# Scatter marks by ScalarE in two passes from turned relative numbers, in place of VectorE's comparison and a copy

## The chip, the core and the metric

The kernel runs on one core of a Trainium2 chip. The core has TensorE (PE, matrix products into PSUM), VectorE (DVE), ScalarE (ACT), GpSimd (POOL) and SyncE (SP), each with its own instruction stream; semaphores order them. The metric is the device time of one execution in microseconds, the median of several runs.

## The reference

Two graph layers over N = 6250 nodes with 128 features and E = 100000 edges, whose `dst` is sorted and whose `src` is not. What matters here is the first layer, attention over edges:

```
h = relu(layernorm(x)); Wh = h @ W
score = Wh[src] @ a1 + W_r_h_i_r @ a2 + Wh[dst] @ a3     # the middle term depends on src and edge type
edge_e = exp(-leaky_relu(score))
h_local = segment_sum(edge_e * Wh[dst], src) / segment_sum(edge_e, src)
```

Its result goes through elu and is added to x; the second layer makes eight messages per node and sums them by `dst`.

## The kernel before

Edges come sorted by `dst`, but the sums are by `src`. So the kernel sorts in between. It computes a table of 49 windows of 128 nodes (Wh, the third score term, and per relation the src scores), kept in SBUF as three bf16 parts that add up to f32. Then comes the **scatter stage**: for every edge, in `dst` order, it takes the table's row of its `dst` and writes it, with an indirect DMA, to the edge's place in `src` order in `rows_d` in HBM. After it, or beside it, runs the **sums stage**: rows are read back in `src` order, scored, weighted and summed into `acc`. Later stages make messages and sum them; they are not touched here.

The scatter stage has 104 groups n = 4i + j (TURNS_A = 26 turns i of HA = 4), each of GA = 8 chunks of 128 edges. One chunk lies in one window of `dst`. A group goes through the engines so:

- SyncE loads eight pieces of edge records into `rec_a` (L575).
- VectorE, `mark_records`: `rel_a`, the `dst` of each edge relative to its chunk's window (L1072, 128x8); `one_a` = (iota == rel), a 128x1024 bf16 matrix of marks, one row per edge (L1074); then `q_a` and `m_a` (L1077, L1078), which push edges outside the window out of bounds; a wait on `a_sent` until the indirect DMAs of the group four before have landed; `rows_a`'s source and type (L1080) and the indices `idx_a` (L1081).
- TensorE, `turn_marks`: eight transposes into bank 0 (L1603), so that the node is on the partition.
- ScalarE, `copy_marks`: bank 0 to `oneT_a` in SBUF (L1361).
- TensorE, `pick_rows`: marks times table, 8 chunks x 3 parts (a helper, L1507); ScalarE, `copy_rows`: into `rows_a` (L1370).
- GpSimd: waits for `a_idx` and `a_copied`, then issues eight indirect DMAs (L750).

`rows_a` and `idx_a` have four slots, `rel_a`, `one_a` and `oneT_a` two.

The order on each engine is written out by hand. Groups 0 to 46 run alone or beside the sorting work; the last 57 or so run beside the sums stage (BOTH = 15 turns), where the program order of each engine is fixed as one scatter group for every two groups of the sums. A sums group on VectorE is: add the sums (L1187), the comparison of its own marks (L1151, 128x768 bf16), cap (L1177), score (L1162 to L1170). On ScalarE: weight, an Exp (L1433), copy of turned marks (L1417), relative numbers (L1408), weighing (L1425). On TensorE: turn (L1668), src scores, weighted sums, and then the scatter's picking in even steps and its turning in odd steps. When GpSimd has issued the last indirect DMA it makes the marks of the remaining sums groups (L763) in VectorE's place.

Of the kernel before, what the change touches and what calls it, by code (L numbers as in the profile page):

```python
# [5 lines left out]
ALU = mybir.AluOpType  # L6
ACT = mybir.ActivationFunctionType
ENG = mybir.EngineType
F32 = mybir.dt.float32
BF16 = mybir.dt.bfloat16  # L10
F16 = mybir.dt.float16
I32 = mybir.dt.int32
ds = bass.ds

P = 128
# [11 lines left out]
F_DST, F_POS, F_SRC, F_TYPE, F_MSG, NF = 0, 1, 2, 3, 4, 5  # L27
# [16 lines left out]
GA, HA = 8, 4  # L44
# [4 lines left out]
ALONE = -(-(-(-EDGES[0] // P) + NW) // (HA * GA))  # L49
BOTH = TURNS_A - ALONE  # L50
# [8 lines left out]
QB, GB, HB, HO, KT = 2, 3, 8, 4, 8  # L59
# [37 lines left out]
def build(nc, x, src, dst, t100, t8, emb, w1, b1, w2, b2, c_r, W, W_r, a, w8, bias, out):  # L97
    with ExitStack() as ctx:
        def sb(name, shape, dt=F32):
            return ctx.enter_context(nc.sbuf_tensor(name, shape, dt))  # L100

        def sem(name):
            return ctx.enter_context(nc.semaphore(name))
# [4 lines left out]
        bank = [ctx.enter_context(nc.psum_tensor(f"bank{i}", [P, 512], F32)) for i in range(8)]  # L108
# [12 lines left out]
        iota_p = sb("iota_p", [P, 1])  # L121
        iota_cb = sb("iota_cb", [P, P], BF16)
        ident = sb("ident", [P, P])
        identb = sb("identb", [P, P], BF16)
        before = sb("before", [P, P])
        ones = sb("ones", [P, P])
# [66 lines left out]
        tab_w = {"d": sb("tab_w_d", [P, P * KD]), "s": sb("tab_w_s", [P, ENTRIES_S])}  # L193
# [52 lines left out]


        rec_a = sb("rec_a", [P, HA, GA, NF])
        rel_a = sb("rel_a", [P, 2, GA])
        q_a = sb("q_a", [P, 2, GA])  # L250
        m_a = sb("m_a", [P, 2, GA])
        idx_a = sb("idx_a", [P, HA, GA], I32)
# [5 lines left out]
        def ring_of(n, h):  # L258
            at = sum(SIZES[:n])
            return work[:, at:at + SIZES[n]].bitcast(BF16).rearrange("p (h s e) -> p h s e", h=h, e=P)  # L260

        one_b, oneT_b, one_a, oneT_a = ring_of(0, HO), ring_of(1, 2), ring_of(2, 2), ring_of(3, 2)
        w8_sb = work[:, 0:R8 * P].rearrange("p (r n) -> p r n", n=P)

        hidT = work[:, 0:HK * R].rearrange("p (k r) -> p k r", k=HK)
# [109 lines left out]
        low = sem("low")  # L375
        a_rec = [sem(f"a_rec{h}") for h in range(HA)]
        a_idx = sem("a_idx")
        a_one = sem("a_one")
        a_turned = sem("a_turned")
        a_oneT = sem("a_oneT")  # L380
        a_got = [sem(f"a_got{b}") for b in range(BANKS_A)]
# [60 lines left out]
        def cols_of(t):  # L442
            return slice(COL[t], COL[t] + LEN[t])
# [7 lines left out]
        def since(eng, s, value):  # L451

            if not isinstance(value, int) or value > 0:
                eng.wait_ge(s, value)
# [10 lines left out]
        class Chain:  # L465
# [5 lines left out]
            def link(self, ins):  # L471
                ins.then_inc(self.s, 1)
                self.k += 1
                self.eng.wait_ge(self.s, self.n + self.k)
# [335 lines left out]
        def _(dve):  # L810
            v = nc.vector
            steps = Chain(dve, vstep)
            link = steps.link
# [37 lines left out]
            for t in range(PARTS):  # L851
                c = slice(COL[t], COL[t] + LEN[t] - 1)
# [50 lines left out]
            for t in range(PARTS):  # L903
                link(v.tensor_scalar(below[:, t, :], iota_c[0:EP, 0:NW], edge_h[:, 2 * t + 1:2 * t + 2], None, ALU.is_gt))
                last = v.scalar_tensor_tensor(sel[:, t, :], iota_c[0:EP, 0:NW], edge_h[:, 2 * t:2 * t + 1], below[:, t, :],
                                              ALU.is_gt, ALU.subtract)
# [37 lines left out]
            with dve.Fori(0, NW // HR) as i:  # L944
                steps.turn(i, 1, 0)
                for t in range(HR):
                    last = v.bn_stats(stats[:, ds(i * HR + t, 1), :].rearrange("p o s -> p (o s)"),
                                      xs[:, ds(i * HR + t, 1), :].rearrange("p o d -> p (o d)"))
# [119 lines left out]
            def mark_records(i, j):  # L1068

                p, n = j % 2, i * HA + j  # L1070
                dve.wait_ge(a_rec[j], 16 * GA * (i + 1))
                link(v.tensor_tensor(rel_a[:, p, :], rec_a[:, j, :, F_DST], tab_w["d"][:, ds(n * GA, GA)], ALU.subtract))  # L1072
                since(dve, a_turned, n - 1)
                v.tensor_tensor(one_a[:, p, :, :], iota_cb[:, :].unsqueeze(1).to_broadcast([P, GA, P]),  # L1074
                                rel_a[:, p, :].unsqueeze(2).to_broadcast([P, GA, P]), ALU.is_equal).then_inc(a_one, 1)

                link(v.scalar_tensor_tensor(q_a[:, p, :], rel_a[:, p, :], -127.0, rel_a[:, p, :], ALU.add, ALU.mult))  # L1077
                link(v.tensor_scalar(m_a[:, p, :], q_a[:, p, :], 0.0, OUT, ALU.is_gt, ALU.mult))  # L1078
                since(dve, a_sent[j], 16 * GA * i)
                v.tensor_copy(rows_a[:, j, :, C_SRC:ROW], rec_a[:, j, :, F_SRC:F_TYPE + 1])  # L1080
                v.tensor_tensor(idx_a[:, j, :], m_a[:, p, :], rec_a[:, j, :, F_POS], ALU.add).then_inc(a_idx, 1)  # L1081

            def mark_turn(i):
                steps.turn(i, 3 * HA, 7)
                for j in range(HA):
                    mark_records(i, j)

            def sums_table(t):
                make_table(1 + t, tot[f"s{t}"], TAIL, KS[t], KD + sum(KS[:t]), NW, -P, EDGES[t], ROWS[t])

            steps.turn(0, 3 * HA, 7)
            mark_records(0, 0)
            numbers(1, rec_y)
            marks(1, range(0, 10))
# [98 lines left out]
            def steps_of(i, ks=range(KT), beside=True):  # L1193

                records = beside and not (isinstance(i, int) and not 0 <= i < BOTH - 1)
                steps.turn(i, 4 * KT + (3 * HA if records else 0), 1 if beside else BOTH + 1)
                for k in ks:
                    for d, make in ((ADD, add_sums), (MARK, one_hot), (CAP, cap), (0, score)):
                        to, slot = i + (k + d) // KT, (k + d) % KT
                        if isinstance(i, int):  # L1200
                            due = 0 <= to * KT + slot < (BESIDE if make is one_hot else SUMS)
                        else:
                            due = beside or make is not one_hot
                        if due:
                            make(to, slot)
                    if records and k % 2 == 0:
                        mark_records(ALONE + 1 + i, k // 2)
# [99 lines left out]
        def _(act):  # L1307
            s = nc.scalar
# [44 lines left out]
            act.wait_ge(recs_out, 16)  # L1353
            act.wait_ge(first_out, 16)

            def copy_marks(i, j):

                p, n = j % 2, i * HA + j
                act.wait_ge(a_turned, n + 1)
                since(act, a_got[BANKS_A - 1], n - 1)  # L1360
                s.copy(oneT_a[:, p, :, :].rearrange("p j e -> p (j e)"), bank[0][:, :].bitcast(BF16)[:, 0:GA * P]).then_inc(a_oneT, 1)  # L1361

            def copy_rows(i, j):

# [47 lines left out]
            def copy_one_hot(i, k):  # L1412

                g = i * KT + k
                act.wait_ge(b_turned, g + 1)
                since(act, b_got[1], g - 1)
                s.copy(oneT_b[:, k % 2, :, :].rearrange("p j e -> p (j e)"), bank[4][:, :].bitcast(BF16)[:, 0:CB * P]).then_inc(b_oneT, 1)  # L1417
# [10 lines left out]
            def weight(i, k):  # L1428

                p, g = k % 2, i * KT + k  # L1430
                act.wait_ge(b_lr, g + 1)
                since(act, b_cap, g - 1)
                s.activation(wg_b[:, p, :], lr_b[:, p, :], ACT.Exp, scale=-1.0).then_inc(b_wg, 1)  # L1433

            def steps_of(i, ks=range(KT), beside=True):

                def valid(d, k):
                    return not isinstance(i, int) or 0 <= i * KT + k + d < SUMS

                def records(j):  # L1440
                    return beside and not (isinstance(i, int) and not (0 <= i < BOTH - 1 or i == BOTH - 1 and j == 0))

                for k in ks:
                    j = AHEAD + k // 2
                    if k % 2 == 0 and records(k // 2) and not (isinstance(i, int) and i == 0 and k == 0):
                        copy_marks(ALONE + i + j // HA, j % HA)
                    if valid(CAP, k):
                        weight(i + (k + CAP) // KT, (k + CAP) % KT)
                    if valid(TURN, k):
                        copy_one_hot(i + (k + TURN) // KT, (k + TURN) % KT)  # L1450
                    if valid(NEAR, k):
                        relative(i + (k + NEAR) // KT, (k + NEAR) % KT, beside)
                    if valid(CAP, k):
                        weigh(i + (k + CAP) // KT, (k + CAP) % KT)
                    if k % 2 and records(k // 2):
                        copy_rows(ALONE + i + j // HA, j % HA)
# [46 lines left out]
        def _(pe):  # L1503
            t_ = nc.tensor

            def mm(o, l, r, start=True, stop=True):
                return t_.matmul(o, l, r, start=start, stop=stop)  # L1507
# [14 lines left out]
            for t in range(PARTS):  # L1522
                at = 0 if t < 2 else LEN[1]
                last = mm(bank[min(1 + t, 2)][0:NW, at:at + LEN[t]], sel[:, t, :], low_dst[:, cols_of(t)])
# [72 lines left out]
            def turn_marks(i, j):  # L1597

                n = i * HA + j
                pe.wait_ge(a_one, n + 1)  # L1600
                since(pe, a_oneT, n)
                for c in range(GA):
                    last = t_.transpose(bank[0][:, :].bitcast(BF16)[:, c * P:(c + 1) * P], one_a[:, j % 2, c, :], identb[:, :])  # L1603
                last.then_inc(a_turned, 1)

            def pick_rows(i, j):
# [182 lines left out]
```

## Time and profile before

| | us |
|---|---|
| median of 3 runs | 2736.56 |
| lowest, highest | 2733.67, 2737.91 |
| profiled execution | 2734.13 |
| its span, first to last instruction | 2732.3 |
| busy: PE 65%, DVE 62%, ACT 35%, POOL 72% | 1787.6, 1685.8, 955.0, 1968.3 |

The scatter stage's indirect DMAs run from 135.8 to 1306.4 us of the span. A line of the profile gives the source line, the engine, the operation, the tiles written and read, the count, the busy time with the mean of one in ns, and the idle time of the engine just ahead of these instructions with what ended it; "issue" is idle time that nothing in the profile explains. The engines wait for each other, so a long wait on one that isn't the bound costs nothing.

### The profile page before, as it was taken

Reading aid. Unit: us, or ns where it says so; the run is one execution under the profiler, and the core shown is the slowest. Engines: PE = TensorE matmul, PEld = TensorE weight load, DVE = VectorE, ACT = ScalarE, POOL = GpSimd, SP = SyncE. Lnnn points to the kernel's source line nnn. Section 1 sums busy time; section 2 is a strip of 40 time slices with the busy share of each in tenths; the row PEclk is TensorE's granted clock in tenths of the full one; section 3 lists DMA queues with packets and bytes.
Section 4 is the critical chain, followed back from the end, with each engine's and each line's share of the span. In section 5 each row is a group of like instructions: output and inputs, shape, how many; then the busy total and the mean of one; then the engine's idle time right before and its main releaser. Section 6 shows DMA issues by size and latency. Waiting matters only on the chain.

```text
span 2732.3 us, 62766 instructions
## 1 busy us (share of the span) xinstructions
PE 1787.6 (65%) x13921; PEld 1491.5 (55%) x13922; DVE 1685.8 (62%) x6702; ACT 955.0 (35%) x2685; POOL 1968.3 (72%) x2127
## 2 busy tenths in 40 slices
PE   2777654438888888888788577555555555555554
PEld 2555433327777777667677433555555555555554
DVE  6754451118777777777677675556565565565654
ACT  1622212217767777677788675000000000000000
POOL 0777777777777777777899611777777777777774
PEclk8865656559999999999999888777777777777766
DMA  3022222225444444443333345222222222222225
GB/s 88 20 57 66 52 63 53 54 68 133 115 114 116 117 117 112 112 123 104 88 107 105 91 182 212 55 55 54 55 55 54 55 54 54 55 55 54 55 54 80
DMA packets 397064, 226.26 MB, mean 83 GB/s; under 512 B 276854, under 2 KB 362896, under 8 KB 396970
## 3 DMA queue, kind: packets, MB, share of 16 engines
q1 hardware_dynamic: 344490, 119.28, 18.9%
q0 software_dynamic: 52480, 105.88, 14.1%
q8 instruction: 39, 0.64, 0.1%
q14 instruction: 55, 0.45, 0.1%
HBM read 140.75 MB, written 87.57 MB: 84 GB/s over the span
## 4 chain that ended last, share of the span: by engine, by line
PE 27%; issue 23%; DVE 19%; POOL 14%; DMA 6%; DVEq 4%; ACT 4%; SPq 2%; ACTq 0%; POOLq 0%
PE bank L1507 26%; POOL rows_d L750 12%; DMA rows_d<-area,idx_a 5%; DVE xs L1289 5%; DVE onehots L1162 4%; DVE area L1187 3%; ACT onehots L1425 3%; DVE onehots L1281 3%; DVEq L420 2%; POOL work L763 1%; DVEq L1187 1%; DVE cap_b L1177 1%; DVE sc_b L1168 1%; SPq L575 1%; PE bank L1668 1%
## 5 line engine op out<-in xcount | busy, mean ns | idle before, releaser
L750 POOL DMA_INDIRECT rows_d<-area,idx_a x832 | 917.3, 1103 | 261.8 <-issue 251.7
L801 POOL DMA_INDIRECT area<-msg_d,rec_c x808 | 763.8, 945 | 355.5 <-issue 348.2
L1507 PE MATMUL bank<-area,onehots 128*128 128x128 f32 x3232 | 574.5, 355 | 460.1 <-DVE onehots L1281 232.2
L1507 PEld LDWEIGHTS bank<-area,onehots 128*128 128x128 f32 x3232 | 545.8, 265 | 489.4 <-issue 485.3
L1507 PE MATMUL bank<-table,work 128*128 x5736 | 564.8, 229 | 35.2 <-issue 30.4
L1507 PEld LDWEIGHTS bank<-table,work 128*128 128x128 bf16 x5736 | 435.0, 99 | 160.5 <-issue 63.2
L1289 DVE TENSOR_TENSOR xs<-xs,bank 128x256 f32 x808 | 338.0, 418 | 225.7 <-PE bank L1507 109.9
L1425 ACT ACTIVATE onehots<-work,cap_b 128x128 f32<-128x128 bf16 x1080 | 334.8, 392 | 103.9 <-DVE cap_b L1177 98.6
L1507 PE MATMUL bank<-xs,onehots 128*128 128x130 f32 x2160 | 296.3, 289 | 101.0 <-DVE area L1187 100.4
L1281 DVE TENSOR_SCALAR onehots<-table,rel_c 128x256 f32<-128x256 f32 x808 | 248.5, 368 | 145.8 <-PE bank L1507 140.0
L1507 PEld LDWEIGHTS bank<-xs,onehots 128*128 128x128 f32 x2160 | 265.7, 197 | 117.1 <-issue 96.8
L1162 DVE SCALAR_TENSOR_TENSOR onehots<-iota_c,xs,bank 128x100 bf16<-128x100 f32 x1080 | 271.4, 312 | 14.8 <-PE bank L1507 13.6
L1187 DVE TENSOR_TENSOR area<-area,bank 128x130 f32 x540 | 157.0, 291 | 159.4 <-issue 92.9
L763 POOL TENSOR_SCALAR work<-iota_cb,rel_b 128x128 bf16<-128x128 bf16 x360 | 209.2, 601 | 19.7 <-issue 11.9
L1361 ACT COPY work<-bank 128x1024 bf16<-128x1024 bf16 x104 | 105.5, 1014 | 283.9 <-PE bank L1603 276.6
L1080 DVE COPY area<-rec_a 128x16 f32<-128x16 f32 x104 | 22.3, 214 | 293.2 <-DMA rows_d<-area,idx_a 290.8
L1603 PE MATMUL bank<-identb,work 128*128 128x128 bf16 x832 | 82.5, 259 | 182.6 <-DVE work L1074 175.2
L1417 ACT COPY work<-bank 128x768 bf16<-128x768 bf16 x180 | 143.7, 798 | 121.3 <-PE bank L1668 120.5
L1603 PEld LDWEIGHTS bank<-identb,work 128*128 128x128 bf16 x832 | 66.5, 117 | 192.0 <-DVE work L1074 165.2
L1370 ACT COPY area<-bank 128x387 f32<-128x387 f32 (+1 forms) x312 | 125.0, 440 | 74.6 <-PE bank L1507 52.7
L1074 DVE TENSOR_TENSOR work<-iota_cb,rel_a 128x1024 bf16<-128x1024 bf16 x104 | 127.4, 1225 | 5.4 <-DVE rel_a L1072 0.2
L1408 ACT ACTIVATE rel_b<-xs,tab_w_s 128x2 f32<-128x2 f32 x540 | 121.4, 294 | 16.5 <-DMA xs<-rows_d 16.5
(217 smaller groups left out, 1589.1 us busy)
## 6 DMA issues: line engine op xcount, KB each, us to landing
xs<-rows_d SPq DMA_DIRECT2D x540, 132.0 KB
msg_d<-area SPq DMA_DIRECT2D x49, 512.0 KB, 2.6
rec_a<-rec_d SPq DMA_DIRECT2D x832, 2.5 KB
rows_d<-area,idx_a POOLq DMA_INDIRECT x832
rec_c<-rec_d SPq DMA_DIRECT2D x808, 2.5 KB
area<-msg_d,rec_c POOLq DMA_INDIRECT x808
out_x<-xs SPq DMA_DIRECT2D x1, 3072.0 KB
xs<-in_x SPq DMA_DIRECT2D x6, 448.0 KB, 6.4
```

Of the source, the lines that this page charges most:

```text
L750: nc.gpsimd.indirect_dma_start(out=rows_d[0:E + (PARTS - 1) * TAIL, :], out_offset=bass.IndirectOffsetOnAxis(ap=idx_a[:, j, c:c + 1], axis=0),
L763: last = nc.gpsimd.tensor_scalar(one_b[:, k % HO, c, :], iota_cb[:, :], rel_b[:, k % 2, c // QB, c % QB:c % QB + 1], None, ALU.is_equal)
L801: nc.gpsimd.indirect_dma_start(out=msg_c[:, g, j, :], out_offset=None, in_=msg_d[:, :], in_offset=bass.IndirectOffsetOnAxis(ap=rec_c[:, g, ...
L1074: v.tensor_tensor(one_a[:, p, :, :], iota_cb[:, :].unsqueeze(1).to_broadcast([P, GA, P]), rel_a[:, p, :].unsqueeze(2).to_broadcast([P, GA, ...
L1162: last = v.scalar_tensor_tensor(junk_b[:, c, :], iota_c[:, 0:R], rows_b[:, k, c // QB, c % QB, C_TYPE:ROW], bank[5 + c // GB][:, (c % GB) ...
L1187: add = v.tensor_tensor(here, here, bank[7][:, b * ACC:(b + 1) * ACC], ALU.add)
L1281: last = v.tensor_scalar(one_c[:, g % (HC // 2), j, :], wide[:, :], rel_c[:, g, j:j + 1], None, ALU.is_equal)
L1289: link(v.tensor_tensor(here, here, bank[2 * g + j // 2][:, j % 2 * WIDE:(j % 2 + 1) * WIDE], ALU.add))
L1417: s.copy(oneT_b[:, k % 2, :, :].rearrange("p j e -> p (j e)"), bank[4][:, :].bitcast(BF16)[:, 0:CB * P]).then_inc(b_oneT, 1)
L1425: last = s.activation(onew_b[:, p, c, :], one_b[:, k % HO, c, :], ACT.Copy, scale=cap_b[:, p, c:c + 1])
L1507: return t_.matmul(o, l, r, start=start, stop=stop)
L1603: last = t_.transpose(bank[0][:, :].bitcast(BF16)[:, c * P:(c + 1) * P], one_a[:, j % 2, c, :], identb[:, :])
```

## The change

`rel_a` becomes bf16 and L1074 is gone. TensorE transposes `rel_a` itself: the source of each transpose is one column of `rel_a` read 128 times, so that bank 0 holds, on every partition p, the relative number of edge e in column e. ScalarE then makes `dist_a` = |p - rel| (Abs, with the partition's number as bias and scale -1) and, in a second pass, `oneT_a` = relu(1 - dist), which is 1 where the number is p and 0 elsewhere. `dist_a` takes the memory of `one_a`. TensorE's next turn waits for the first pass. In the sums stage the second pass stands behind the copy of the sums' turned marks.

```
-        rel_a = sb("rel_a", [P, 2, GA])
+        rel_a = sb("rel_a", [P, 2, GA], BF16)
...
                 dve.wait_ge(a_rec[j], 16 * GA * (i + 1))
-                link(v.tensor_tensor(rel_a[:, p, :], rec_a[:, j, :, F_DST], tab_w["d"][:, ds(n * GA, GA)], ALU.subtract))
                 since(dve, a_turned, n - 1)
-                v.tensor_tensor(one_a[:, p, :, :], iota_cb[:, :].unsqueeze(1).to_broadcast([P, GA, P]),
-                                rel_a[:, p, :].unsqueeze(2).to_broadcast([P, GA, P]), ALU.is_equal).then_inc(a_one, 1)
-
+                v.tensor_tensor(rel_a[:, p, :], rec_a[:, j, :, F_DST], tab_w["d"][:, ds(n * GA, GA)],
+                                ALU.subtract).then_inc(a_rel, 1)
+                dve.wait_ge(a_rel, n + 1)
...
-            def copy_marks(i, j):
+            def distances(i, j):
 
                 p, n = j % 2, i * HA + j
                 act.wait_ge(a_turned, n + 1)
+                s.activation(dist_a[:, p, :, :].rearrange("p j e -> p (j e)"), bank[0][:, :].bitcast(BF16)[:, 0:GA * P],
+                             ACT.Abs, bias=iota_p[:, 0:1], scale=-1.0).then_inc(a_dist, 1)
+
+            def make_marks(i, j):
+
+                p, n = j % 2, i * HA + j
+                act.wait_ge(a_dist, n + 1)
                 since(act, a_got[BANKS_A - 1], n - 1)
-                s.copy(oneT_a[:, p, :, :].rearrange("p j e -> p (j e)"), bank[0][:, :].bitcast(BF16)[:, 0:GA * P]).then_inc(a_oneT, 1)
+                s.activation(oneT_a[:, p, :, :].rearrange("p j e -> p (j e)"), dist_a[:, p, :, :].rearrange("p j e -> p (j e)"),
+                             ACT.Relu, bias=ones[:, 0:1], scale=-1.0).then_inc(a_oneT, 1)
+
+            def copy_marks(i, j):
+
+                distances(i, j)
+                make_marks(i, j)
...
                     if k % 2 == 0 and records(k // 2) and not (isinstance(i, int) and i == 0 and k == 0):
-                        copy_marks(ALONE + i + j // HA, j % HA)
+                        distances(ALONE + i + j // HA, j % HA)
                     if valid(CAP, k):
                         weight(i + (k + CAP) // KT, (k + CAP) % KT)
                     if valid(TURN, k):
                         copy_one_hot(i + (k + TURN) // KT, (k + TURN) % KT)
+                    if k % 2 == 0 and records(k // 2) and not (isinstance(i, int) and i == 0 and k == 0):
+                        make_marks(ALONE + i + j // HA, j % HA)
...
                 n = i * HA + j
-                pe.wait_ge(a_one, n + 1)
-                since(pe, a_oneT, n)
+                pe.wait_ge(a_rel, n + 1)
+                since(pe, a_dist, n)
                 for c in range(GA):
-                    last = t_.transpose(bank[0][:, :].bitcast(BF16)[:, c * P:(c + 1) * P], one_a[:, j % 2, c, :], identb[:, :])
+                    last = t_.transpose(bank[0][:, :].bitcast(BF16)[:, c * P:(c + 1) * P],
+                                        rel_a[:, j % 2, c:c + 1].to_broadcast([P, P]), identb[:, :])
```

## Rows read from the trace of the kernel before

**Rows 1.** Groups of instructions over the whole span; idle time ahead of them, by releaser.
```profile
L750 POOL DMA_INDIRECT rows_d<-area,idx_a x832 | 917.3, 1103 | 261.8 <-issue 251.7 <-ACT area L1370 9.2 <-DVE idx_a L1081 0.6
...
L1361 ACT COPY work<-bank 128x1024 bf16<-128x1024 bf16 x104 | 105.5, 1014 | 283.9 <-PE bank L1603 276.6 <-issue 7.1
...
L1074 DVE TENSOR_TENSOR work<-iota_cb,rel_a 128x1024 bf16<-128x1024 bf16 x104 | 127.4, 1225 | 5.4 <-DVE rel_a L1072 0.2
```

**Rows 2.** Stretch, length, busy PE, PEld, DVE, ACT, POOL; granted clock; DMA share; GB/s.
```profile
700.00:1270.00 570.00, 474.28 (x5038) 404.21 (x5037) 445.63 (x2132) 407.97 (x1261) 452.63 (x386) 0.97 0.44 115
```

**Rows 3.** The same view for L750 alone, before and after 600 us; POOL busy.
```profile
135.00:600.00 465.00, 357.29 (x351) 0.59 0.24 57
600.00:1310.00 710.00, 560.05 (x481) 0.96 0.44 115
```

**Rows 4.** Timeline of one period, 826 to 837 us, VectorE and GpSimd: start, duration, instruction.
```profile
826.57 0.17 DVE L1080 COPY area<-rec_a 128x16 f32<-128x16 f32 x1 [0.78 <-DMA rows_d<-area,idx_a]
...
828.62 0.95 DVE L1151 TENSOR_TENSOR work<-iota_cb,rel_b 128x768 bf16<-128x768 bf16 x1
...
833.15 0.96 DVE L1151 TENSOR_TENSOR work<-iota_cb,rel_b 128x768 bf16<-128x768 bf16 x1
833.27 1.68 POOL L750 DMA_INDIRECT rows_d<-area,idx_a  x1 [0.30 <-issue]
...
836.25 1.23 DVE L1074 TENSOR_TENSOR work<-iota_cb,rel_a 128x1024 bf16<-128x1024 bf16 x1
836.53 1.79 POOL L750 DMA_INDIRECT rows_d<-area,idx_a  x1 [0.30 <-issue]
```

**Rows 5.** Timeline, first and last of the 56 L1074 after 600 us.
```profile
619.72 1.22 DVE L1074 TENSOR_TENSOR work<-iota_cb,rel_a 128x1024 bf16<-128x1024 bf16 x1
620.14 1.65 POOL L750 DMA_INDIRECT rows_d<-area,idx_a  x1 [0.30 <-issue]
...
1260.76 1.22 DVE L1074 TENSOR_TENSOR work<-iota_cb,rel_a 128x1024 bf16<-128x1024 bf16 x1
1261.05 1.78 POOL L750 DMA_INDIRECT rows_d<-area,idx_a  x1 [0.30 <-issue]
```

**Rows 6.** Timeline, two L1074 before 600 us and the L750 beside each.
```profile
488.87 0.97 POOL L750 DMA_INDIRECT rows_d<-area,idx_a  x1 [0.30 <-issue]
489.00 1.22 DVE L1074 TENSOR_TENSOR work<-iota_cb,rel_a 128x1024 bf16<-128x1024 bf16 x1
...
520.33 1.23 DVE L1074 TENSOR_TENSOR work<-iota_cb,rel_a 128x1024 bf16<-128x1024 bf16 x1
520.89 1.50 POOL L750 DMA_INDIRECT rows_d<-area,idx_a  x1 [0.30 <-issue]
```

**Rows 7.** Waits from 700 to 1270 us: total, times, longest.
```profile
PE bank L1507 <- DVE area L1187: 82.7, 92, 2.1
ACT onehots L1425 <- DVE cap_b L1177: 80.6, 46, 3.2
ACT work L1417 <- PE bank L1668: 76.1, 48, 1.9
...
DVE area L1080 <- DMA rows_d<-area,idx_a: 25.9, 35, 2.0
```

**Rows 8.** Busy VectorE by stretch: L1074 alone, then L1151 alone.
```profile
600.00:1310.00 710.00, 68.58 (x56) 0.96 0.44 115
...
600.00:1310.00 710.00, 114.46 (x120) 0.96 0.44 115
```

**Rows 9.** Groups of ScalarE's instructions by shape, whole span.
```profile
L1408 ACT ACTIVATE rel_b<-xs,tab_w_s 128x2 f32<-128x2 f32 x540 | 121.4, 294 | 16.5 <-DMA xs<-rows_d 16.5
...
L1491 ACT ACTIVATE area<-area 128x1024 f32<-128x1024 f32 x49 | 51.8, 1056 | 18.4 <-DVE area L1257 18.4
...
L1433 ACT ACTIVATE wg_b<-lr_b 128x6 f32<-128x6 f32 x180 | 38.0, 211 | 5.3 <-DVE lr_b L1170 1.7
...
L1433 ACT ACT_TABLE_LOAD x1 | 1.3, 1283 | 0.0
```

**Rows 10.** Timeline of TensorE, 832 to 836 us: the first 13 products of a picking.
```profile
834.79 1.38 PE L1507 MATMUL bank<-table,work 128*128 x13
```

**Rows 11.** Timeline of TensorE where the scatter stage has ended.
```profile
1309.96 0.82 PE L1668 MATMUL bank<-identb,work 128*128 128x128 bf16 x6 [11.93 <-POOL work L763]
```

More of the change, by code:

```diff
@@ L260, in ring_of @@
             return work[:, at:at + SIZES[n]].bitcast(BF16).rearrange("p (h s e) -> p h s e", h=h, e=P)
-        one_b, oneT_b, one_a, oneT_a = ring_of(0, HO), ring_of(1, 2), ring_of(2, 2), ring_of(3, 2)
+        one_b, oneT_b, dist_a, oneT_a = ring_of(0, HO), ring_of(1, 2), ring_of(2, 2), ring_of(3, 2)
         w8_sb = work[:, 0:R8 * P].rearrange("p (r n) -> p r n", n=P)
@@ L377, in build @@
         a_idx = sem("a_idx")
-        a_one = sem("a_one")
+        a_rel = sem("a_rel")
+        a_dist = sem("a_dist")
         a_turned = sem("a_turned")
@@ L1083, in mark_turn @@
             def mark_turn(i):
-                steps.turn(i, 3 * HA, 7)
+                steps.turn(i, 2 * HA, 7)
                 for j in range(HA):
@@ L1089, in sums_table @@
                 make_table(1 + t, tot[f"s{t}"], TAIL, KS[t], KD + sum(KS[:t]), NW, -P, EDGES[t], ROWS[t])
-            steps.turn(0, 3 * HA, 7)
+            steps.turn(0, 2 * HA, 7)
             mark_records(0, 0)
@@ L1195, in steps_of @@
                 records = beside and not (isinstance(i, int) and not 0 <= i < BOTH - 1)
-                steps.turn(i, 4 * KT + (3 * HA if records else 0), 1 if beside else BOTH + 1)
+                steps.turn(i, 4 * KT + (2 * HA if records else 0), 1 if beside else BOTH + 1)
                 for k in ks:
```

## The prediction

> **What bounds the kernel now.** I read the profile in this order: the costliest groups, the engines' busy time by stretch, the idle time before GpSimd's instructions, then the timeline of single periods. The first view names the pieces of the scatter stage: 832 indirect DMAs issued by GpSimd (L750), 104 comparisons of VectorE that make the marks (L1074), and 104 copies of ScalarE that bring the turned marks back (L1361) [rows 1]. A group of the stage has eight of the first and one of each other.
>
> From 700 to 1270 us, where the scatter runs beside the weighted sums, TensorE is busy for 83%, VectorE 78%, ScalarE 72% and GpSimd 79% of the time [rows 2]. Busy shares don't tell here who sets the pace; the idle time does. Of the 261.8 us that GpSimd is idle ahead of an L750, 251.7 is "issue", 0.303 us each over 832, and only 9.2 is for ScalarE's copies and 0.6 for VectorE's indices [rows 1]. So from its first indirect DMA to its last GpSimd has the next one ready; the 0.30 us is its own turn-around. The stage is 832 times (duration + 0.303 us), and another engine's gain is worth nothing unless GpSimd's duration shrinks.
>
> Does it? An undisturbed L750 takes 0.97 us [rows 6]. The mean is 357.29/351 = 1.018 us before 600 us and 560.05/481 = 1.164 after [rows 3]. At 0.972 each the two stretches would be 341.2 and 467.5 us, so 16.1 and 92.5 us are excess. The timeline shows its source. The L750 of 836.53 started 0.28 us after a mark comparison (L1074, 836.25 to 837.48) and took 1.79 us, 0.82 too much; the L750 of 833.27 started 0.12 us after the other two-input comparison of VectorE (L1151, to 834.10) and took 1.68, 0.71 too much [rows 4]. Before 600 us, one that started 0.56 us after L1074 took 1.50, and one of 488.87, started 0.13 us before L1074, took its 0.97 [rows 6]. All four fit one rule: an L750 that starts while such a comparison runs is held until some 0.13 us before the comparison's end, and one already started isn't. So VectorE's comparison is a cost on GpSimd's path, though VectorE isn't the bound.
>
> VectorE is close behind. In this stretch of 386/8 = 48.2 groups of 11.81 us [rows 2] it waits 25.9 us for landings [rows 7], 0.54 per group: its own period is 11.27.
>
> **Part 1: the comparison L1074 goes.** VectorE is freed of 1.225 us per group [rows 1], 127 us in all, none of it directly on the path. GpSimd is freed of what L1074 holds. There are 56 of them after 600 us [rows 8]. I followed them in the timeline: from the first (an L750 of 1.65 us) to the last (1.78) nearly all sit some 0.3 us ahead of an L750 [rows 5]; 56 x 0.81 = 46 us. Bounds: 0, if something else lengthens those issues, and 92.5 us. Before 600 us the other 48 meet an L750 at chance offsets, some for half a microsecond, most for nothing [rows 6]; of the 16.1 us there I take 14. Bounds: 0 and 16.
>
> **Part 2: L1151 stays, and its phase changes.** The rest of the excess, 92.5 - 46 = 46 us over 120 of them [rows 8], is 0.39 us each, 0.78 per group. This is the unknown of the sum. VectorE is tied to GpSimd once a group: L1080 waits for the last DMA of the group four before, and the two L1151 follow it by some 2.05 and 6.6 us (826.57, 828.62, 833.15 [rows 4]). With L1074 gone VectorE waits in nearly every group, so they fall at about the same places of GpSimd's period of 1.275 us. In the period of rows 4, where it waited, the second cost 0.71. By the rule above one comparison costs at most 0.95 - 0.13 = 0.82 and at chance offsets 0.82 x 0.82 / 2 / 1.275 = 0.26. Bounds per group: 0 and 1.64; I take 0.7, one that is caught and one that mostly isn't, so 56 x 0.08 = 4 us gained. Ends: 44 us gained, 48 lost.
>
> **Part 3: ScalarE makes two passes.** L1361 (1.014 us [rows 1]) becomes Abs from PSUM and Relu from SBUF, both over 128x1024. Nearest rows: an ACTIVATE of 1024 from SBUF takes 1.056 us; one with a bias in SBUF shows 294 ns for 2 elements against 211 for 6 without [rows 9]. Each pass lies between 1.01 and 1.14 us; I take 1.1, which adds 1.2 us per group. ScalarE is busy 407.97/48.2 = 8.5 us of 11.8 [rows 2] and becomes 9.7; it is covered by its wait for VectorE's cap, 80.6/48.2 = 1.7 us per group, and another of 1.6 for TensorE's turns [rows 7]. The Relu stands behind the copy L1417, so the marks reach TensorE later. Its row picking started at 834.79 behind the sums, without a wait for them [rows 10]. L1361 would end near 833.5, L1417 (0.80) near 834.4, the Relu near 835.4: picking is 0.6 us late. TensorE is busy 474.28/48.2 = 9.8 us and waits 82.7/48.2 = 1.7 us per group for VectorE's sums (L1187) [rows 2, 7]. VectorE comes 1.2 us sooner, so the 0.6 stays inside a wait. Behind TensorE and ScalarE, copied rows wait for GpSimd anyway. Cost: 0. With that cover gone it is up to 1.2 us x 56 = 67 us, less the gain.
>
> At the first group nothing covers: GpSimd waits for the copy there [rows 1]. VectorE saves 1.2 us and ScalarE adds 1.2: 0.
>
> **Part 4: the rest.** The transposes keep their shape; their source is one bf16 column read 128 times, which no row shows in bf16. Eight loads could each be 0.2 us longer before TensorE's 1.7 us of waits are used up, and shorter ones gain nothing on GpSimd's path: 0, and at worst another 1 us per group. The waits on a_rel and a_dist replace a chain wait and one on a_oneT: what stands behind them (VectorE's q_a, TensorE's next turn) has its input 1 us earlier or at the same time. No DMA queue is passed.
>
> **Where the time goes next.** When the scatter ends, GpSimd turns to L763, and TensorE has then waited 11.93 us for it [rows 11]. So all that GpSimd gains moves the rest forward whole.
>
> **Sum.** 46 + 14 + 4 = 64 us off the profiled execution's 2734.1 us (span 2732.3): 2670. That execution lies 2.4 us under the median of 2736.6, so 2672 for a median. The new period is 8 x 1.275 + 0.7 = 10.9 us; VectorE's own is 11.27 - 1.23 = 10.0, ScalarE's 9.7, TensorE's 9.8 plus little: GpSimd stays the bound, by under 1 us.
>
> The Trainium skill (SBUF — State Buffer, Who interferes with whom) says that a VectorE instruction with two SBUF inputs contends with GpSimd instructions that read SBUF and not with those that only write, and infers that descriptor generation is of the second kind. By that L1074 wouldn't hold L750, and the sum would be rival 1's. The offsets in rows 4 and 6 speak against it here.
>
> **Rivals.**
> Rival 1, no change: the long L750s have another cause and only coincide with L1074. GpSimd keeps its pace: 2734 to 2737 us. Against it: the excess follows the offset in four cases. 4%.
> Rival 2, a part of the gain: both L1151 fall near their worst offsets, 1.5 us per group, or ScalarE's late marks hold TensorE to a period near 11.6. GpSimd's period is 11.4 to 11.7: 56 x 0.1 to 0.4 and 14 before: 2700 to 2716 us. 14%.
> Rival 3, more: L1151 falls free, GpSimd's period is 10.3 to 10.5, level with VectorE: 56 x 1.3 to 1.5 and 14: 2638 to 2650 us. 12%.
> Rival 4, slower: Abs isn't in the table that Exp uses, so each group loads two tables of 1.28 us [rows 9]. ScalarE is busy 9.7 + 2.6 = 12.3 us, with waits in its row up to 14. It decides once ScalarE passes 11.8. 56 x 0.5 to 2.2 less 14: +14 to +109, near 2790 us. For it: no Abs runs in this kernel. Against it: L1433 loads a table once for all its 180 Exp, with copies between. 3%.
> The Trainium skill (ScalarE: Activation LUTs, Table sets: the hidden batching unit) says abs, relu, copy and identity are in every set; by that rival 4 is void.
>
> **The numbers.** The forecast, 2655 to 2700 us, has 67%; rivals 3, 2, 1 and 4 have 12, 14, 4 and 3%. The range is 2648 to 2706: it reaches into rivals 3 and 2. A measurement can tell some 0.2%, 5.5 us. Faster 92%, same 4%, slower 4% (rival 4 and a cover that fails).
>
> **What would show it.** Mean L750 near 0.98 us before 600 and 1.06 after; no L750 of 1.79 us but beside L1151; still no wait ahead of it but issue; the first L763 near 1242 us in place of 1306; L1080 waiting some 0.9 us a group; TensorE waiting less for L1187; two ACTIVATEs of 1.0 to 1.15 us; one table load on L1433 as now. Wrong if L750 waits for L1370, if L1151 lengthens more of them than before, or if the long ones stay without L1074.

## The result

| | before | after |
|---|---|---|
| median, us | 2735.42 (4 runs) | 2666.96 (4 runs) |
| lowest, highest | 2733.67, 2737.91 | 2665.34, 2667.39 |
| ratio, 95% interval | | 0.9748 (0.9731 to 0.9765) |
| profiled execution | 2734.13 | 2666.56 |
| scatter stage, first to last indirect DMA | 135.8 to 1306.4 | 136.4 to 1236.2 |

The change makes the kernel 2.5% faster, 67.6 us in the profiled executions, where 64 were forecast.

The groups of instructions of the kernel after, as in [rows 1]:

```profile
L751 POOL DMA_INDIRECT rows_d<-area,idx_a x832 | 846.4, 1017 | 261.6 <-issue 251.3 <-ACT area L1383 10.0 <-DVE idx_a L1081 0.3
L1368 ACT ACTIVATE work<-work,ones 128x1024 bf16<-128x1024 bf16 x104 | 120.5, 1158 | 2.0
L1360 ACT ACTIVATE work<-bank,iota_p 128x1024 bf16<-128x1024 bf16 x104 | 116.1, 1117 | 253.1 <-PE bank L1618 246.3 <-issue 6.6
```

GpSimd's idle time ahead of its indirect DMAs is the same within 0.2 us (261.6, 261.8 before); its busy time fell from 917.3 to 846.4, by 70.9 us. That is the whole gain: the stage is 70.8 us shorter, and 3 us of it are given back, where the stage ends (below). ScalarE's two passes take 1.117 and 1.158 us. The Trainium skill (ScalarE: Activation LUTs, What ACT_TABLE_LOAD costs) gives 280 ns and 0.833 ns an element for a pass whose bias is a 128x1 operand, 1133 ns here as an estimate; the trace agrees within 2.2%.

The same indirect DMAs before and after 600 us of the span, as in [rows 3]:

```profile
135.00:600.00 465.00, 353.49 (x362) 0.62 0.25 60
600.00:1310.00 710.00, 492.87 (x471) 0.98 0.46 123
```

The means are 0.976 and 1.046 us, in place of 1.018 and 1.164. What is above 0.972 is 2 and 35 us, in place of 16 and 92.5.

The waits from 700 to 1200 us (total, times, longest), as in [rows 7]:

```profile
POOL rows_d L751 <- issue: 112.9, 370, 0.3
ACT work L1430 <- PE bank L1684: 66.6, 46, 1.7
...
DVE onehots L1162 <- PE bank L1522: 28.3, 35, 1.0
PE bank L1522 <- DVE area L1187: 20.8, 42, 0.9
PE bank L1522 <- ACT work L1368: 18.8, 36, 0.6
```

GpSimd still waits for nothing but its own 0.30 us. But three things differ from the forecast. VectorE no longer waits for the landing of indirect DMAs in this stretch at all (25.9 us in the 570 us of [rows 7]). It waits for TensorE's scores instead. TensorE waits for ScalarE's second pass (L1368). And ScalarE's wait for VectorE's cap, 80.6 us in the same 570 us, is gone:

```profile
700.00:1200.00 500.00, 448.50 (x4793) 379.45 (x4792) 377.26 (x1982) 433.09 (x1245) 387.45 (x370) 0.99 0.47 125
```

The columns are those of [rows 2]. ScalarE is busy 87% and TensorE 90% of the stretch, where they were at 72% and 83%.

The timeline shows both things at once, in one period of the kernel after:

```profile
832.57 0.95 DVE L1151 TENSOR_TENSOR work<-iota_cb,rel_b 128x768 bf16<-128x768 bf16 x1
...
832.61 1.75 POOL L751 DMA_INDIRECT rows_d<-area,idx_a  x1 [0.30 <-issue]
...
833.57 1.17 ACT L1368 ACTIVATE work<-work,ones 128x1024 bf16<-128x1024 bf16 x1
...
834.88 1.25 PE L1522 MATMUL bank<-table,work 128*128 x9 [0.50 <-ACT work L1368]
```

L1151 still holds an indirect DMA (0.78 us here), and TensorE's picking waits 0.50 us and begins at 834.88, 0.14 us behind the end of the Relu (834.74).

Where the scatter stage ends, [rows 11] showed TensorE waiting 11.93 us for GpSimd. After, in the same place:

```profile
1239.42 7.17 POOL L764 TENSOR_SCALAR work<-iota_cb,rel_b 128x128 bf16<-128x128 bf16 x12 [3.20 <-ACT onehots L1438]
...
1242.99 0.51 PE L1684 MATMUL bank<-identb,work 128*128 128x128 bf16 x6 [0.50 <-POOL work L764]
```

Now GpSimd waits 3.20 us, for ScalarE's weighing, and TensorE only 0.50: the other engines are no longer ahead of GpSimd.

### The profile page after: what moved, and what is told of

The parts are those of the page before. It is cut to its first block, busy times and chain, and to the rows that moved or that the text cites. A ratio compares the mean times of both kernels' runs of the same rounds, so it can differ in the third digit from the quotient of the medians.

```text
span 2664.7 us, 62766 instructions
## 1 busy us (share of the span) xinstructions
PE 1786.5 (67%) x13921; PEld 1485.7 (56%) x13922; DVE 1579.9 (59%) x6598; ACT 1063.2 (40%) x2789; POOL 1899.9 (71%) x2127
## 4 chain that ended last, share of the span: by engine, by line
PE 37%; issue 20%; DVE 19%; POOL 9%; ACT 7%; DVEq 4%; SPq 2%; DMA 2%; ACTq 0%; POOLq 0%
PE bank L1522 34%; POOL rows_d L751 7%; DVE xs L1289 5%; DVE onehots L1162 4%; DVE onehots L1281 3%; ACT work L1368 2%; ACT onehots L1438 2%; DVE area L1187 2%; PE bank L1684 2%; DVEq L421 1%; POOL work L764 1%; DVE work L1151 1%; DMA rows_d<-area,idx_a 1%; ACT work L1360 1%; ACT rel_b L1421 1%
## 5 line engine op out<-in xcount | busy, mean ns | idle before, releaser
L751 POOL DMA_INDIRECT rows_d<-area,idx_a x832 | 846.4, 1017 | 261.6 <-issue 251.3
L1522 PE MATMUL bank<-xs,onehots 128*128 128x130 f32 x2160 | 288.0, 284 | 35.3 <-DVE area L1187 34.5
L1522 PEld LDWEIGHTS bank<-xs,onehots 128*128 128x128 f32 x2160 | 259.2, 193 | 45.0 <-issue 32.6
L1187 DVE TENSOR_TENSOR area<-area,bank 128x130 f32 x540 | 157.2, 291 | 157.8 <-issue 91.7
L764 POOL TENSOR_SCALAR work<-iota_cb,rel_b 128x128 bf16<-128x128 bf16 x360 | 210.2, 605 | 21.3 <-issue 12.1
L1360 ACT ACTIVATE work<-bank,iota_p 128x1024 bf16<-128x1024 bf16 x104 | 116.1, 1117 | 253.1 <-PE bank L1618 246.3
L1618 PE MATMUL bank<-identb,rel_a 128*128 128x128 bf16 x832 | 79.4, 252 | 161.0 <-DVE rel_a L1074 153.0
L1618 PEld LDWEIGHTS bank<-identb,rel_a 128*128 128x128 bf16 x832 | 63.7, 113 | 169.7 <-DVE rel_a L1074 143.2
L1151 DVE TENSOR_TENSOR work<-iota_cb,rel_b 128x768 bf16<-128x768 bf16 x120 | 114.7, 956 | 12.8 <-ACT rel_b L1421 12.6
```

Source lines behind the costliest of these rows:

```text
L751: nc.gpsimd.indirect_dma_start(out=rows_d[0:E + (PARTS - 1) * TAIL, :], out_offset=bass.IndirectOffsetOnAxis(ap=idx_a[:, j, c:c + 1], axis=0),
L764: last = nc.gpsimd.tensor_scalar(one_b[:, k % HO, c, :], iota_cb[:, :], rel_b[:, k % 2, c // QB, c % QB:c % QB + 1], None, ALU.is_equal)
L1187: add = v.tensor_tensor(here, here, bank[7][:, b * ACC:(b + 1) * ACC], ALU.add)
```

## Experiments

All ratios are to the kernel before, run on the same chip; the kernel after is 0.9748. A difference of 0.001 is 2.7 us. A period is the time of one scatter group beside the sums stage: 11.8 us before, 10.8 after.

**GpSimd's hold or VectorE's time?** Both runs give VectorE its 1.2 us of work back, once with one input from SBUF, once with two.

```
                 dve.wait_ge(a_rel, n + 1)
+                v.tensor_reduce(few[:, :], iota_c[:, :].unsqueeze(1).to_broadcast([P, GA, P]), mybir.AxisListType.X, ALU.add)
```

> The kernel after with an unneeded sum of 128x1024 f32 (one SBUF input, some 1.1 to 1.2 us) on VectorE where L1074 stood; nothing of the result changes. If the gain came from GpSimd being released, the indirect DMAs stay as short as in the kernel after (mean near 0.98 us before 600 us of the span, near 1.06 behind it), and only VectorE's own period, 10.0 + 1.2 = 11.2 us against 10.8, sets a new bound: 56 x 0.4 = 22 us lost, about 2690 us. If the gain came from VectorE's freed time, all of it goes: about 2735 us, as in the run with the unneeded comparison.

```
                 dve.wait_ge(a_rel, n + 1)
+                v.tensor_tensor(spare[:, :, :], iota_cb[:, :].unsqueeze(1).to_broadcast([P, GA, P]),
+                                rec_a[:, j, :, F_DST].unsqueeze(2).to_broadcast([P, GA, P]), ALU.is_equal)
```

> The kernel after with an unneeded comparison of 128x1024 with two SBUF inputs (as L1074, written to a tile that nobody reads) where L1074 stood. By the theory of the held GpSimd the indirect DMAs grow again to means of 1.02 and 1.16 us and the time returns to about 2735 us, some 45 us above the run with the sum. By the theory of VectorE's freed time both runs are equal.

The sum: 0.9833 (0.9817 to 0.9849), 23 us over the kernel after. The comparison: 1.0002 (0.9992 to 1.0012), all of the gain gone. VectorE's groups, of the one and of the other, are alike in length:

```profile
L1079 DVE TENSOR_REDUCE few<-iota_c 128x8 f32<-128x1024 f32 x104 | 126.8, 1220 | 3.7 <-DVE rel_a L1076 0.2
```

```profile
L1079 DVE TENSOR_TENSOR spare<-iota_cb,rec_a 128x1024 bf16<-128x1024 bf16 x104 | 127.4, 1225 | 3.8 <-DVE rel_a L1076 0.2
```

and the indirect DMAs are not (sum first; columns as in [rows 3]):

```profile
135.00:600.00 465.00, 354.33 (x363) 0.58 0.25 61
600.00:1310.00 710.00, 493.29 (x470) 0.98 0.45 119
```

```profile
135.00:600.00 465.00, 358.06 (x352) 0.60 0.23 57
600.00:1310.00 710.00, 559.31 (x480) 0.96 0.43 115
```

With the sum they stay at 0.976 and 1.050 us, with the comparison they return to 1.017 and 1.165, the values of the kernel before. So two thirds of the gain stay when VectorE has its work back, and they are the hold on GpSimd. The other third is there only with VectorE's time: with the sum the period is 11.2 us (356 indirect DMAs in the 500 us from 700), and GpSimd waits up to 1.9 us. The two added instructions also differ in what they write, 128x8 against 128x1024; the next run bears on that.

**The comparison in another form.** The kernel before, with only this changed:

```
-                v.tensor_tensor(one_a[:, p, :, :], iota_cb[:, :].unsqueeze(1).to_broadcast([P, GA, P]),
-                                rel_a[:, p, :].unsqueeze(2).to_broadcast([P, GA, P]), ALU.is_equal).then_inc(a_one, 1)
+                for c in range(GA):
+                    last = v.tensor_scalar(one_a[:, p, c, :], iota_cb[:, :], rel_a[:, p, c:c + 1], None, ALU.is_equal)
+                last.then_inc(a_one, 1)
```

> The kernel before with L1074 alone changed: eight comparisons of 128x128 with one SBUF input and a scalar per partition in place of the one with two SBUF inputs; ScalarE's copy stays. If it is the two-input form that holds GpSimd, the mean indirect DMA falls as in the kernel after (0.98 before 600 us, 1.08 behind) though VectorE still makes the marks, and the time comes to 2680 to 2700 us on the scale of 2735 before (0.98 to 0.985). If VectorE's loop becomes too long to stay loaded (28 instructions more per turn of the loop; the run with six comparisons, 28 more than the kernel before, stalled 3 us per turn), about 50 us of it are given back: 2735. If VectorE's time is what counts: no change.

Measured 0.9842 (0.9826 to 0.9859), 43 us faster than before, with ScalarE's single copy and VectorE still making the marks. Its indirect DMAs:

```profile
135.00:600.00 465.00, 354.29 (x362) 0.63 0.25 60
600.00:1310.00 710.00, 500.00 (x471) 0.99 0.45 119
```

The same 0.979 and 1.062 us. GpSimd waits 1.9 us at the longest here: it has become faster than VectorE, whose busy share is 82% in this run.

The eight write the same matrix of marks as L1074, so it isn't the output that holds GpSimd. But each takes only 0.25 us, so that by the prediction's rule each could hold an indirect DMA for 0.12 us at most: this run can't tell one input from a short instruction. A row of the kernel after can. L1187 adds sums with one input in SBUF and one in PSUM, three in a row of 0.39 us each:

```profile
826.88 1.16 DVE L1187 TENSOR_TENSOR area<-area,bank 128x130 f32 x3 [0.56 <-issue]
...
827.22 0.97 POOL L751 DMA_INDIRECT rows_d<-area,idx_a  x1 [0.30 <-issue]
...
827.95 0.95 DVE L1151 TENSOR_TENSOR work<-iota_cb,rel_b 128x768 bf16<-128x768 bf16 x1
...
828.50 1.25 POOL L751 DMA_INDIRECT rows_d<-area,idx_a  x1 [0.30 <-issue]
```

Behind 600 us, 97 indirect DMAs of that trace start during an L1187, and none takes over 0.98 us. The one of 828.50 starts during L1151 and is held, to 0.12 us before its end.

The Trainium skill (SBUF — State Buffer, Who interferes with whom) has an instruction with two SBUF inputs contend with GpSimd instructions that read SBUF, and infers that descriptor generation needs the write interface, which such an instruction leaves free. Here the indirect DMA, which takes its indices from SBUF, is held by the comparison in the kernel before, in the kernel after (L1151) and in the run with the unneeded one; where neither comparison is left its mean is 0.973 us (the run with six comparisons, below). The measurement decides against the inference. The same section says that a VectorE instruction with one SBUF input and no two-port mode doesn't contend, and the run with the sum agrees.

**What the second pass costs.** First added to the kernel before, then left out of the kernel after, then moved.

```
-                s.copy(oneT_a[:, p, :, :].rearrange("p j e -> p (j e)"), bank[0][:, :].bitcast(BF16)[:, 0:GA * P]).then_inc(a_oneT, 1)
+                s.copy(mid_a[:, :, :].rearrange("p j e -> p (j e)"), bank[0][:, :].bitcast(BF16)[:, 0:GA * P]).then_inc(a_dist, 1)
+                act.wait_ge(a_dist, n + 1)
+                s.activation(oneT_a[:, p, :, :].rearrange("p j e -> p (j e)"), mid_a[:, :, :].rearrange("p j e -> p (j e)"),
+                             ACT.Relu).then_inc(a_oneT, 1)
```

> The kernel before with ScalarE's copy of the marks followed at once by an unneeded second pass of 128x1024 (Relu of marks that are 0 or 1); nothing else changes. If the second pass is covered, as the prediction has it, the time is that of before within 5 us, the period 11.8 us. If it isn't, up to 1.2 x 56 = 67 us more.

Measured 0.998 (0.997 to 0.999), 5 us faster if anything. That alone doesn't show that the pass is covered, for two things changed at once:

```profile
L752 POOL DMA_INDIRECT rows_d<-area,idx_a x832 | 900.8, 1083 | 271.7 <-issue 259.7 <-ACT area L1376 9.8 <-DVE idx_a L1083 2.1
```

GpSimd is idle for 9.9 us more than in [rows 1] and busy for 16.5 less. The comparisons meet its indirect DMAs at other offsets: behind 600 us those that start in the marks' comparison lose 16 us in place of 46, those in the sums' comparison 60 in place of 47. So the pass costs nothing on balance here; how much of the 9.9 us is its own isn't shown.

```
-                             ACT.Abs, bias=iota_p[:, 0:1], scale=-1.0).then_inc(a_dist, 1)
+                             ACT.Copy, scale=0.0).then_inc(a_dist, 1)
...
-                s.activation(oneT_a[:, p, :, :].rearrange("p j e -> p (j e)"), dist_a[:, p, :, :].rearrange("p j e -> p (j e)"),
-                             ACT.Relu, bias=ones[:, 0:1], scale=-1.0).then_inc(a_oneT, 1)
...
-                pe.wait_ge(a_oneT, n + 1)
+                pe.wait_ge(a_dist, n + 1)
```

> The kernel after without ScalarE's second pass, and with the first as a copy times 0, which TensorE picks with: all the marks are 0, so the first layer's edges add nothing. What the second pass costs as it stands. GpSimd as the bound: the same period of 10.8 us and 2667 us within 5. If the passes share in the bound: 10.4 to 10.7 us and 10 to 20 us faster.

The marks are all 0 here, so this run leaves out what the edges add. Measured 0.9794 (0.9777 to 0.981): 13 us slower than the kernel after, though less work is done. Neither expectation held. The waits from 700 to 1200 us and the indirect DMAs tell why:

```profile
POOL rows_d L751 <- issue: 110.4, 362, 0.3
...
DVE area L1080 <- DMA rows_d<-area,idx_a: 43.8, 39, 2.1
```

```profile
600.00:1310.00 710.00, 505.21 (x470) 0.97 0.45 120
```

This is the state that the prediction described: GpSimd is the bound, VectorE waits for landings (0.97 us a group). And then L1151 costs GpSimd 505.21 - 470 x 0.972 = 48 us, 0.4 us each, in place of 35 us, 0.29 each, in the kernel after. Read together, the two traces say that ScalarE's second pass delays the others just enough that VectorE no longer runs against the landings, and L1151 meets the indirect DMAs at cheaper offsets. No run moved the offsets alone, so this is argued.

```
                     if k % 2 == 0 and records(k // 2) and not (isinstance(i, int) and i == 0 and k == 0):
-                        distances(ALONE + i + j // HA, j % HA)
+                        copy_marks(ALONE + i + j // HA, j % HA)
...
-                    if k % 2 == 0 and records(k // 2) and not (isinstance(i, int) and i == 0 and k == 0):
-                        make_marks(ALONE + i + j // HA, j % HA)
```

> The kernel after with ScalarE's second pass right behind the first in the sums stage too, ahead of the copy of the sums' turned marks. If the late marks are covered, as the prediction has it, the time stays at 2667 within 3 us, since GpSimd's chain doesn't change. If TensorE's wait for them has become part of the bound, the time falls or rises by 10 us or more.

Measured 0.9752 (0.9736 to 0.9769), the kernel after's time: the order of the second pass and the copy doesn't matter to it. The waits did move: from 700 to 1200 us TensorE no longer waits for the second pass, and VectorE's cap waits 31.1 us for ScalarE's weight instead.

**How much room VectorE has.**

```
                 dve.wait_ge(a_rel, n + 1)
+                v.tensor_reduce(few[:, 0:4], iota_c[:, :].unsqueeze(1).to_broadcast([P, 4, P]), mybir.AxisListType.X, ALU.add)
```

> The kernel after with an unneeded sum of 128x512 f32 (0.6 us, one SBUF input) on VectorE where L1074 stood. By the prediction VectorE has 0.8 us to spare per group and this costs nothing (2667 us, 0.975). If VectorE, TensorE and ScalarE together are level with GpSimd at 10.8 us already, as the periods of the run with six comparisons suggest, part of it shows: 0.1 to 0.3 us x 56 = 6 to 17 us.

Measured 0.9772 (0.9756 to 0.9789), 0.24% or 6.6 us over the kernel after, at the edge of what the intervals tell. The sum takes 0.69 us. The stage is 7.9 us longer in the trace, and GpSimd, idle for 277.6 us ahead of its indirect DMAs in place of 261.6, has gaps of up to 1.9 us. The room that the prediction gave VectorE, 10.9 less 10.0 us, isn't all there.

**The other comparison, L1151.** In all slots, in half, in six of eight, and with other changes:

```
-                v.tensor_tensor(one_b[:, k % HO, :, :], iota_cb[:, :].unsqueeze(1).to_broadcast([P, CB, P]),
-                                rel_b[:, k % 2, :, :].rearrange("p b q -> p (b q)").unsqueeze(2).to_broadcast([P, CB, P]),
-                                ALU.is_equal).then_inc(b_one, 1)
+                for c in range(CB):
+                    last = v.tensor_scalar(one_b[:, k % HO, c, :], iota_cb[:, :], rel_b[:, k % 2, c // QB, c % QB:c % QB + 1],
+                                           None, ALU.is_equal)
+                last.then_inc(b_one, 1)
```

> The kernel after with L1151, the comparison of the sums' marks with two SBUF inputs (0.95 us), as six comparisons of 128x128 with one SBUF input and a scalar per partition. The held GpSimd: its remaining excess of 35 us behind 600 us falls to under 8, and its period to 10.3 us; ScalarE and TensorE are then nearly level, so 20 to 30 us faster than the kernel after, 2637 to 2647 us. If the six short ones hold GpSimd as long as the one, or another engine is the bound at 10.8 us already, the time stays near 2667 us.

Measured 0.9892 (0.9875 to 0.9908): 39 us slower than the kernel after. The hold is gone (mean 456.29/469 = 0.973 us):

```profile
600.00:1310.00 710.00, 456.29 (x469) 0.93 0.44 117
```

and something else came. VectorE's timeline shows it, once at the end of each turn of its loop; the L1081, one per group, give the period:

```profile
831.10 1.16 DVE L1188 TENSOR_TENSOR area<-area,bank 128x130 f32 x3 [3.88 <-issue]
...
846.34 0.23 DVE L1081 TENSOR_TENSOR idx_a<-m_a,rec_a 128x8 int32<-128x8 f32 x1
857.77 0.16 DVE L1081 TENSOR_TENSOR idx_a<-m_a,rec_a 128x8 int32<-128x8 f32 x1
868.67 0.16 DVE L1081 TENSOR_TENSOR idx_a<-m_a,rec_a 128x8 int32<-128x8 f32 x1
...
877.99 1.16 DVE L1188 TENSOR_TENSOR area<-area,bank 128x130 f32 x3 [3.94 <-issue]
```

VectorE stands for 3.9 us where a turn ends, twelve times in the stage, and the profile's queue of instruction loads moves 117 packets in place of 55. And even without the stall a turn of four groups takes 877.99 - 831.10 - 3.94 = 42.95 us, 10.7 a group (10.2 for the group just behind a stall, then 11.4 and 10.9), with GpSimd waiting (0.9 to 4.1 us ahead of each group's first indirect DMA) though its own pace is 10.2.

> The kernel after with L1151 as six one-input comparisons in the even slots of the sums' ring only, 20 instructions more per turn of VectorE's loop in place of 40. The excess of the indirect DMAs behind 600 us falls from 35 us to about 15, without the 3 us stall per turn if that came from the longer loop. If GpSimd alone is the bound: 20 us faster than the kernel after. If the other engines are level with it at 10.8 us: within 5 us of it.

> The kernel after with L1151 as six one-input comparisons in six of its eight slots, 30 instructions more per turn of VectorE's loop (the eight mark comparisons in the kernel before were 28 more and didn't stall). Excess of the indirect DMAs under 12 us, no stalls, period held at 10.8 us by the other engines: the time of the kernel after within 6 us. If it stalls, 30 us slower.

> The same with ScalarE's second pass right behind the first. If ScalarE's order is part of what holds the period at 10.8 us, this is the fastest, 10 to 20 us under the kernel after (0.968 to 0.971); else it equals the run before it.

In half of the slots: 0.9752 (0.9736 to 0.9769), no stall. The excess behind 600 us fell from 35 to 12 us (468.23 us for 469) and the time is still that of the kernel after:

```profile
L751 POOL DMA_INDIRECT rows_d<-area,idx_a x832 | 822.5, 989 | 282.7 <-issue 268.8 <-ACT area L1389 9.4 <-DVE idx_a L1081 4.6
```

GpSimd is busy for 23.9 us less than in the kernel after and idle for 21.1 more: here it is no longer the bound.

In six of eight: 0.9885 (0.9868 to 0.9901), with the stall again (116 packets), and 0.9899 (0.9883 to 0.9916) with the second pass right behind the first. The run with eight mark comparisons shows 204 instructions of VectorE in one turn of four groups and doesn't stall; this one shows 202 and does. So the count alone doesn't decide; what does wasn't settled.

> The run with six comparisons and, as in the run with one pass, without ScalarE's second pass and with marks of 0. The loop of VectorE is as long as in the run with six comparisons, so it stalls some 3 us per turn here too; the periods between the stalls tell. If ScalarE's second pass is what holds the others at 10.8 us, they fall to 10.2 to 10.4 us, GpSimd's own. If VectorE or TensorE holds them, they stay at 10.8.

Like the run with one pass, it leaves out what the edges add. Measured 0.9775 (0.9758 to 0.9791), stalls included. VectorE's L1081 between two stalls:

```profile
815.67 1.16 DVE L1188 TENSOR_TENSOR area<-area,bank 128x130 f32 x3 [4.04 <-issue]
...
831.33 0.17 DVE L1081 TENSOR_TENSOR idx_a<-m_a,rec_a 128x8 int32<-128x8 f32 x1
841.56 0.17 DVE L1081 TENSOR_TENSOR idx_a<-m_a,rec_a 128x8 int32<-128x8 f32 x1
851.81 0.17 DVE L1081 TENSOR_TENSOR idx_a<-m_a,rec_a 128x8 int32<-128x8 f32 x1
...
860.44 1.16 DVE L1188 TENSOR_TENSOR area<-area,bank 128x130 f32 x3 [3.80 <-issue]
```

10.23 and 10.25 us: GpSimd's own pace of 8 x 1.275, reached as soon as the second pass is gone and nothing holds GpSimd. A turn without its stall takes 860.44 - 815.67 - 3.80 = 40.97 us, 10.2 a group, for 10.7 with the second pass. So in the kernel after two bounds lie on one another: GpSimd with what L1151 takes (10.2 + 0.6), and the ring of ScalarE, TensorE and VectorE, which wait for each other, with two passes (10.8). Which of the waits in the ring set its length was not tried one by one. Taking away only one of the two bounds gains nothing, as the run in half of the slots and the run with one pass show.

No version tried beats the kernel after.

## Why the prediction was right, and where it wasn't

**GpSimd sets the pace, and L1074 holds it: right, and shown.** The unneeded comparison brings the old times of the indirect DMAs back, the sum of equal length doesn't, and the eight short comparisons release GpSimd without the change.

**Part 1, 46 + 14 us.** Before 600 us the excess fell by 16.1 - 1.6 = 14.5 us (forecast 14). Behind it, it fell by 57 us. Put down to the comparison in which each L750 starts, the excess before was 46.0 us for L1074 and 46.6 for L1151, and after it is 34.6 for L1151: L1074's part is the 46 of the forecast.

**Part 2, L1151's share: mis-sized, and for a reason that missed.** The term was 4 us gained; it was 12 (from 46.6 to 34.6 us). The step that failed is "With L1074 gone VectorE waits in nearly every group": in the kernel after VectorE waits for no landing between 700 and 1200 us. The run with one pass shows what the step described: there VectorE does wait, and L1151 costs 48 us.

**Part 3, the second pass costs 0: so it came, but GpSimd isn't the only bound.** The lengths were right (1.12 and 1.16 us for 1.1), and the picking is late as worked out (0.5 us for 0.6). The run with two passes in the kernel before isn't slower, though GpSimd is idle 9.9 us more in it. In the kernel after, leaving the pass out alone gains nothing; it shows as a cost, 10.7 for 10.2 us a group, once L1151 is replaced too. What failed is "GpSimd stays the bound, by under 1 us", with VectorE at 10.0 us, ScalarE at 9.7 and TensorE at 9.8. Those were each engine's busy time and own waits, taken one by one. Together, waiting for each other in a fixed order, the three need 10.8 us, which is GpSimd's 10.8 too: in the run in half of the slots GpSimd waits and the time stays. The forecast period of 10.9 us was met by two bounds, of which it named one. That the unnamed one lies no higher is luck: nothing in the working kept it there. It is also luck that the gain in part 2 beyond the forecast (12 us for 4) was partly given back at the end of the stage (3 us).

**"All that GpSimd gains moves the rest forward whole": nearly.** The first L764 comes at 1239.4 us (forecast near 1242), 67.0 us sooner, where the last indirect DMA is over 70 us sooner. The 3.2 us between are GpSimd's new wait for ScalarE: the 11.93 us of lead that the other engines had at this place were used up by the same second bound. **The rivals:** rival 1 is refuted by the first two runs. Rival 4 didn't come: L1446 loads one table, once, as before. Rival 3 (more gain as L1151 falls free) couldn't have come, since the second bound stands at 10.8 us. The second half of rival 2, ScalarE's late marks as a bound, is nearest to what that bound is, but at 10.8 us and not 11.6.

## What to carry to other kernels

An engine that isn't the bound can still lengthen the bound's instructions: look for one instruction of the busiest queue that has two durations, and for what starts just ahead of the long ones. The gain of taking that away ends at the next ring of engines, and that ring's period is read from a run in which the first bound is gone, not by adding up each engine's busy time. A loop body that grows by some instructions can cost more than it saves, in a stall that shows as "issue" at the end of every turn.

## What the runs showed of the hardware that wasn't expected

- A comparison of VectorE with two inputs in SBUF holds an indirect DMA that GpSimd starts meanwhile until some 0.13 us before its end (0.53 to 0.82 us in the rows of the kernel before); a reduction of the same length (1.220 us) with one input doesn't, nor does a sum (L1187) with one input in SBUF and one in PSUM. Eight one-input comparisons of 128x128 held it so little that the mean stayed at 0.979 us before 600 us.
- Less work on ScalarE made the kernel 0.5% slower. Its trace has VectorE's comparisons at dearer offsets in GpSimd's period (0.40 us each for 0.29); that the missing pass moved them is argued.
- VectorE's loop stalled some 3.9 us a turn where the trace shows 202 and 212 instructions of VectorE per turn, and not at 172, 176, 192 and 204. Each time it stalled, the queue of instruction loads moved twice the packets (116 and 117 for 55 to 57). That these loads are the stall is argued.
